# Selective scan on turned blocks: GpSimd scales the blocks for the state two ahead in front of its additions

## The chip, the cores and the metric

The kernel runs on one core of a Trainium2 chip. The metric is the device time of one execution in microseconds, the median of several runs. The engines are TensorE (PE), VectorE (DVE), ScalarE (ACT), GpSimd (POOL) and SyncE (SP); each runs its own instructions in order, and they meet through semaphores only.

## The reference

A decoder of four layers over `x` of 4 x 256 tokens of 256 features. Each layer adds attention, cross attention and a feed-forward part to `x`, behind a layer norm. The change lies in the "attention" of the last layer, which is a selective state-space scan over 512 channels and 16 states:

```python
xz = x @ W_in
xp, z = jnp.split(xz, 2, axis=-1)
xc = jax.nn.silu(conv3(xp) + conv_b)            # depthwise, along the sequence
x_dbl = xc @ W_x                                # dt_in, Bm (16 columns), Cm (16 columns)
dt = jax.nn.softplus(dt_in @ W_dt + b_dt)
A = -jnp.exp(A_log)                             # 512 channels x 16 states

def step(h, ins):
    u_t, dt_t, B_t, C_t = ins
    dA = jnp.exp(dt_t[:, :, None] * A)
    h = dA * h + dt_t[:, :, None] * B_t[:, None, :] * u_t[:, :, None]
    y_t = jnp.einsum('bds,bs->bd', h, C_t)
    return (h, y_t)
...
y = (y + xc * D) * jax.nn.silu(z)
return y @ W_out
```

## The kernel before

The program is a row of stages, each written by hand for every engine; no scheduler moves anything. All engines but SP end a stage together. The stage that matters is `L3Attn`, the selective scan.

**Tiling.** The 1024 tokens are two halves `h` of 512 tokens. A block is 128 channels by 512 tokens (float32). For each half there are 16 states `s` and 4 channel blocks `i`: 128 items `n`, `items[n] = (h, s, i)`. Counted over both halves the states are `S` = 0 to 31, and item `m = 4 S + i`.

**What a state needs.** With tokens on partitions ("turned"), B and C are one value per partition.
- `dtuT[h]` holds dt times u turned, as four token blocks `b`. For state `S` each token block is scaled by its column of B into `scaled[S % 2]`: blocks 0 and 1 by ACT (L2569), blocks 2 and 3 by POOL (L2604). `scaled` has two buffers, so the scaling for `S` waits until PE has read the buffer for `S - 2` (signal "m bu").
- `product(m)` (L2288): PE turns the scaled blocks back, four transposes per item, into one of three PSUM banks. It waits for all scalings of the state and for the scan of item `m - 3`.
- ACT makes the decays `a` for each item (L2562, an exponential; ring of four).
- DVE scans each item along the tokens (L2434: one input is the decay in SBUF, the other PE's product in PSUM) into `st`, a ring of six.
- `turn_states(m)` (L2300): PE turns the scanned item into the PSUM banks 4 to 7, one per token block. It waits until the state before has been taken out of these banks.
- Take: each token block of the turned state, times its column of C, is summed over the states into `acc[h]`. DVE takes blocks 0 and 1 with its own addition (L2443; L2445 for the first state of a half). ACT takes blocks 2 and 3 (L2580) into `part`, a ring of three, and POOL adds them to `acc[h]` (L2598). For the first state of a half ACT writes `acc` itself and POOL adds nothing.

**Order.** All engines walk the same steps `n` from -22 to 148. In step `n` PE makes `product(n + 1)` and, in the steps with `n % 4` of 1 and 2, turns two items of the state five steps back. DVE scans item `n - 1`; the takes of state `S` stand in steps `4 S + 7` and `4 S + 8`. The front of the second half (input products L2330, convolution L2452 to L2457, silu, row and column products L2338 and L2345, softplus with ACT's logarithm and exponential L2465 to L2535, the turning of dt times u L2362 and L2541) is spread over the steps 5 to 54, its softplus over 30 to 50. The gates (z products L2370, copies L2551, silu L2555) are in steps 55 to 60 and 90 to 95, the output sums (L2381 to L2421) and the output products (L2393, L2428) of the first half in 72 to 87; those of the second half stand behind the last item.

**POOL's list** has a loop of its own over `S`, shown below: at each turn first the two additions of state `S`, then the two scalings for state `S + 2`. `p.wait_ge` waits for a count on a named signal.

Of the kernel before, what the change touches and what calls it, by code (L numbers as in the profile page):

```python
# [12 lines left out]
ALU = mybir.AluOpType  # L13
# [3 lines left out]
B, S, D, NT = 4, 256, 256, 8  # L17
# [277 lines left out]
class WeightWork:  # L295
# [173 lines left out]
    def pool(self, p):  # L469
        sig, L, e = self.sig, self.lanes, p.e  # L470
        for _ in range(36):
            yield
        cv, sv = (L[:, c:c + 2048].rearrange("p (g n) -> p g n", n=128) for c in (2048, 0))
        p.wait_ge(sig["ctx scale"], 1)
        p.wait_ge(sig["int8 turned"], 4)
        e.tensor_tensor(sv, cv, self.f_rc.unsqueeze(2).to_broadcast([128, 16, 128]), ALU.mult).then_inc(*sig.up("ctx scaled"))
# [1757 lines left out]
class L3Attn:  # L2234
# [347 lines left out]
    def pool(self, p):  # L2582
        sig, e = self.sig, p.e
        for xp in self.xp:
            for c in (0, 257):
                e.memset(xp[:, :, c:c + 1], 0.0).then_inc(*sig.up("m edges"))
        for a in self.a:
            for c in (0, 256):
                e.memset(a[:, c:c + 1], 0.0).then_inc(*sig.up("m edges"))
        for S in range(-2, 32):  # L2590
            if S >= 0 and S % 16:
                h = S // 16
                for j, b in enumerate(self.BY_ACT):
                    k = len(self.BY_ACT) * (S - 1 - h) + j
                    acc = self.acc[h][:, b, :]
                    p.wait_ge(sig["m taken act"], len(self.BY_ACT) * S + j + 1)
                    p.wait_ge(sig["m added"], k - len(self.BY_ACT) + 1)
                    e.tensor_tensor(acc, acc, self.part[k % 3], ALU.add).then_inc(*sig.up("m added"))  # L2598
            if S + 2 < 32:
                h, s = divmod(S + 2, 16)  # L2600
                for b in (2, 3):
                    p.wait_ge(sig["m kept"], self.number["turn", h, 3] + 1)
                    p.wait_ge(sig["m bu"], 4 * S + 4)
                    e.tensor_scalar(self.scaled[S % 2][:, b, :], self.dtuT[h][:, b, :], self.BC[h][:, b, s:s + 1], None,  # L2604
                                    ALU.mult).then_inc(*sig.up("m scaled pool"))


class L3Cross:
# [1072 lines left out]
```

## Time and profile before

| | us |
|---|---|
| median of 3 runs | 2499.41 (2495.97 to 2501.86) |
| profiled execution, its own time | 2497.36 |
| its span, first to last instruction | 2495.2 |
| busy in the span: PE, DVE, ACT, POOL | 1947, 1530, 1172, 1028 |

The profile's page shows the busy time of each engine, the chain of work that ended last (followed back from the last instruction to what released it), and the costliest groups of instructions by line. Busy shares over the whole span are means over stages of different kinds, so the stage is read by itself: by the busy times of a stretch and by the timeline, which gives for each instruction its start, its duration, its engine and line, and the idle time ahead of it with the engine and line that ended that idle. Equal instructions that follow each other are drawn into one row with their count; the duration is then that of all of them.

### The profile page before, as it was taken

The page shows a single profiled execution, that of the slowest core. Times are in us where ns is not written, and L with a number is a line of the kernel's source. Part 1 is how long each engine was busy: PE and PEld are TensorE (multiplying, and loading weights), DVE is VectorE, ACT ScalarE, POOL GpSimd, SP SyncE. Part 2 cuts the span into 40 slices and gives each one's busy share as a digit, 9 for nine tenths or more (in the row PEclk, how much of TensorE's full clock was granted, in tenths as well). Part 3 has the DMA queues.
Part 4 walks back from the last instruction along what each step waited for, and adds up shares of the span by engine and source line. Part 5 has one row for each costly group of instructions (what it writes and reads, how often), then busy time and mean ns, then how long its engine had stood idle before and what let it go on. Part 6 is the DMA issues. An engine that isn't in the chain of part 4 may idle for free.

```text
span 2495.2 us, 37851 instructions
## 1 busy us (share of the span) xinstructions
PE 1947.0 (78%) x13204; PEld 1451.6 (58%) x13281; DVE 1530.2 (61%) x4044; ACT 1172.0 (47%) x2531; POOL 1028.0 (41%) x1500
## 2 busy tenths in 40 slices
PE   6999957999956999655654554459999999997991
PEld 4888834666624555422543444437878888775661
DVE  4867476466665556465655444457888888775333
ACT  2356736344447343275644524316555555553330
POOL 3247831022131112100533433436676767764444
PEclk9999978999958899856866777789999999998996
DMA  6124410000000300000000000041111111106543
GB/s 249 43 93 135 162 68 1 2 2 1 28 1 1 147 2 2 36 1 0 1 1 0 1 0 0 1 162 39 48 46 39 56 39 39 59 22 221 110 138 103
DMA packets 57693, 130.93 MB, mean 52 GB/s; under 512 B 6657, under 2 KB 23553, under 8 KB 55521
## 3 DMA queue, kind: packets, MB, share of 16 engines
q1 hardware_dynamic: 52656, 115.80, 13.5%
q0 software_dynamic: 4560, 12.46, 2.3%
q8 instruction: 107, 1.75, 0.3%
q14 instruction: 82, 0.66, 0.1%
q10 hardware_dynamic: 288, 0.26, 0.0%
HBM read 100.31 MB, written 26.08 MB: 51 GB/s over the span
## 4 chain that ended last, share of the span: by engine, by line
PE 40%; issue 13%; POOL 8%; DVE 7%; ACT 4%; DMA 1%; SPq 0%; POOLq 0%; DVEq 0%; ACTq 0%
PE ps L2727 4%; POOL W L2604 4%; PE ps L2749 3%; PE ps L2773 3%; PE ps L3179 3%; PE ps L2781 2%; PE ps L2718 2%; PE ps L2709 2%; PE ps L2710 2%; PE ps L1072 2%; PE ps L1112 2%; PE ps L2737 2%; PE ps L2790 1%; PE ps L1139 1%; PE ps L1092 1%
## 5 line engine op out<-in xcount | busy, mean ns | idle before, releaser
L2288 PE MATMUL ps<-C,W 128*128 128x128 f32 x512 | 107.0, 375 | 197.7 <-issue 153.5
L2434 DVE TENSOR_TENSOR_SCAN K<-W,ps 128x512 f32<-128x512 f32 x128 | 152.4, 1211 | 162.1 <-PE ps L2288 135.4
L2288 PEld LDWEIGHTS ps<-C,W 128*128 128x128 f32 x512 | 90.7, 200 | 216.0 <-issue 211.2
L3037 POOL TENSOR_TENSOR K<-K 128x512 f32<-128x512 f32 x128 | 145.1, 1134 | 146.8 <-DVE K L2834 146.7
L1305 ACT ACTIVATE K<-ps 128x768 f32<-128x768 f32 (+1 forms) x128 | 110.7, 865 | 152.7 <-PE ps L1112 150.9
L2977 ACT ACTIVATE K<-ps,K 128x256 f32<-128x256 f32 x128 | 60.8, 475 | 213.5 <-DVE K L2818 213.5
L237 POOL TENSOR_SCALAR Z<-Z 128x1 f32<-128x1 f32 x80 | 19.0, 237 | 326.4 <-DVE Z L232 326.4
L2829 DVE TENSOR_SCALAR K<-ps,K 128x128 f32<-128x128 f32 x384 | 130.9, 404 | 27.0 <-POOL K L3054 26.5
L1350 POOL CAST K<-K 128x8 bf16<-128x8 f32 x64 | 15.0, 234 | 290.5 <-issue 156.5
L2727 PE MATMUL ps<-K 128*128 128x256 f32 x512 | 131.8, 380 | 0.7 <-ACT K L2996 0.7
L1256 DVE TENSOR_REDUCE K<-ps 128x2 f32<-128x256 f32 x192 | 98.0, 552 | 41.7 <-PE ps L1092 40.4
L2818 DVE TENSOR_REDUCE K<-ps 128x2 f32<-128x512 f32 x128 | 87.9, 687 | 52.4 <-PE ps L2710 52.0
L2604 POOL TENSOR_SCALAR W<-K 128x512 f32<-128x512 f32 x64 | 99.5, 1568 | 46.6 <-ACT K L2541 45.8
L729 POOL TENSOR_TENSOR K<-K 128x512 f32<-128x512 f32 x64 | 66.7, 1042 | 103.9 <-DVE K L677 103.8
L2580 ACT ACTIVATE K<-ps,K 128x512 f32<-128x512 f32 x62 | 41.9, 680 | 136.9 <-PE ps L2300 136.7
L1112 PE MATMUL ps<-K 32*128 32x256 bf16 (+1 forms) x1536 | 96.2, 258 | 0.8 <-ACT K L1305 0.8
L2773 PE MATMUL ps<-W,K 128*128 128x512 bf16 x352 | 88.2, 385 | 8.1 <-DMA W<-split_weights 5.3
L2598 POOL TENSOR_TENSOR W<-W,K 128x512 f32<-128x512 f32 x30 | 37.9, 1283 | 133.4 <-ACT K L2580 133.4
L2727 PEld LDWEIGHTS ps<-K 128*128 128x128 f32 x512 | 87.3, 190 | 7.6 <-ACT K L2990 1.0
L2562 ACT ACTIVATE W<-K 128x510 f32<-128x510 f32 x128 | 90.5, 711 | 0.1
L1239 ACT ACTIVATE K<-ps 128x512 bf16<-128x512 f32 (+1 forms) x80 | 44.7, 560 | 96.5 <-PE ps L1072 58.4
L2749 PE MATMUL ps<-W,C 128*128 128x256 bf16 x720 | 88.2, 273 | 0.0
(526 smaller groups left out, 5864.0 us busy)
## 6 DMA issues: line engine op xcount, KB each, us to landing
W<-split_weights SPq DMA_DIRECT2D x32, 768.0 KB, 4.3
split_weights<-W SPq DMA_DIRECT2D x40, 384.0 KB, 2.6
W<-in_m SPq DMA_DIRECT2D x32, 256.0 KB, 4.6
results<-K SPq DMA_DIRECT2D x63, 128.0 KB, 2.4
W<-split_weights SPq DMA_DIRECT2D x1, 5376.0 KB, 16.9
W<-in_wproj SPq DMA_DIRECT2D x16, 256.0 KB, 3.0
W<-in_m SPq DMA_DIRECT2D x32, 128.0 KB, 5.6
W<-split_weights SPq DMA_DIRECT2D x1, 3072.0 KB, 20.6
```

Of the source, the lines that this page charges most:

```text
L1112: m = t.e.matmul(self.probabilities_bank(b, j, k), y[:, k * 128:k * 128 + 128], x[:, q0:256], start=i == 0 and not self.causal(b), stop=i ...
L1256: m = e.tensor_reduce(to[:, :, i:i + 1], banks.rearrange("p (j k) -> p j k", j=2)[:, :, c0:c1], AX.X, ALU.max, negate=True)
L1305: e.activation(to, made, ACT.Exp, scale=self.SCALE).then_inc(*self.up("exp"))
L2288: o = t.e.transpose(self.ps[1 + m % 3][:, b * 128:(b + 1) * 128], self.scaled[S % 2][:, b, i * 128:(i + 1) * 128], self.g.ident)
L2434: e.tensor_tensor_scan(self.st[m % 6], self.a[m % 4], ps[1 + m % 3][:, :], 0.0, ALU.mult, ALU.add).then_inc(*sig.up("m scan"))
L2562: e.activation(self.a[n % 4].rearrange("p (b n) -> p b n", b=2)[:, :, 1:256], self.dt[h][:, i, :].rearrange("p (b n) -> p b n", b=2)[:, :, ...
L2604: e.tensor_scalar(self.scaled[S % 2][:, b, :], self.dtuT[h][:, b, :], self.BC[h][:, b, s:s + 1], None, ALU.mult).then_inc(*sig.up("m scale ...
L2727: m = e.matmul(ps[6][:, 0:256], V[:, k, (i // 2) * 128:(i // 2 + 1) * 128], T[:, k * 256:(k + 1) * 256], start=k == 0, stop=k == 1)
L2749: m = e.matmul(ps[7][:, a * 256:(a + 1) * 256], self.o8[n % 3][:, i * 256 + a * 128:i * 256 + (a + 1) * 128], W[:, p * 512 + i * 256:p * 5 ...
L2773: m = e.matmul(bk[:, :], xs[:, cross, k, (j - 1) * 128:j * 128], W[:, p * 512:(p + 1) * 512], start=k == 0 and p == 0, stop=k == 1 and p == 2)
L2829: m = e.tensor_scalar(o[:, hs], ps[2 + u % 2][:, hs], mv[:, h, 0:1], r[:, h:h + 1], ALU.subtract, ALU.mult)
L3037: e.tensor_tensor(Pv, Pv, st[:, 4:6].unsqueeze(2).to_broadcast([128, 2, 256]), ALU.mult).then_inc(*sig.up("x scaled"))
```

## The change

In POOL's loop the two blocks change places and the additions go one turn later. A turn `S` now first scales for state `S + 2`, then adds state `S - 1`; the loop has one turn more. The waits of every instruction and the instructions themselves are the same.

```diff
-        for S in range(-2, 32):
-            if S >= 0 and S % 16:
-                h = S // 16
-                for j, b in enumerate(self.BY_ACT):
-                    k = len(self.BY_ACT) * (S - 1 - h) + j
-                    acc = self.acc[h][:, b, :]
-                    p.wait_ge(sig["m taken act"], len(self.BY_ACT) * S + j + 1)
-                    p.wait_ge(sig["m added"], k - len(self.BY_ACT) + 1)
-                    e.tensor_tensor(acc, acc, self.part[k % 3], ALU.add).then_inc(*sig.up("m added"))
+        for S in range(-2, 33):
             if S + 2 < 32:
                 h, s = divmod(S + 2, 16)
                 for b in (2, 3):
                     ...
                     p.wait_ge(sig["m bu"], 4 * S + 4)
                     e.tensor_scalar(self.scaled[S % 2][:, b, :], self.dtuT[h][:, b, :], self.BC[h][:, b, s:s + 1], None,
                                     ALU.mult).then_inc(*sig.up("m scaled pool"))
+            if S >= 1 and (S - 1) % 16:
+                h = (S - 1) // 16
+                for j, b in enumerate(self.BY_ACT):
+                    k = len(self.BY_ACT) * (S - 2 - h) + j
+                    acc = self.acc[h][:, b, :]
+                    p.wait_ge(sig["m taken act"], len(self.BY_ACT) * (S - 1) + j + 1)
+                    p.wait_ge(sig["m added"], k - len(self.BY_ACT) + 1)
+                    e.tensor_tensor(acc, acc, self.part[k % 3], ALU.add).then_inc(*sig.up("m added"))
```

POOL's list at the start of the stage, before. Rows name the line, the operation, the memories (W and K are two areas of SBUF) and the count; `TENSOR_SCALAR` is the scaling (L2604 before, L2596 now), `TENSOR_TENSOR` the addition (L2598 before, L2605 now):

```order
L2589 MEMSET W 128x1 x8
L2604 TENSOR_SCALAR W<-K 128x512 x6
L2598 TENSOR_TENSOR W<-W,K 128x512 x2
L2604 TENSOR_SCALAR W<-K 128x512 x2
L2598 TENSOR_TENSOR W<-W,K 128x512 x2
```

The same place now:

```order
L2589 MEMSET W 128x1 x8
L2596 TENSOR_SCALAR W<-K 128x512 x10
L2605 TENSOR_TENSOR W<-W,K 128x512 x2
L2596 TENSOR_SCALAR W<-K 128x512 x2
L2605 TENSOR_TENSOR W<-W,K 128x512 x2
```

The first additions (state 1) stood behind the scalings for states 0 to 2; now they stand behind those for states 0 to 4, and so the list goes on: behind each pair of additions comes the scaling that was two pairs later before. POOL's list at the end of the stage, before:

```order
L2598 TENSOR_TENSOR K<-K 128x512 x2
L2604 TENSOR_SCALAR W<-K 128x512 x2
L2598 TENSOR_TENSOR K<-K 128x512 x2
L2604 TENSOR_SCALAR W<-K 128x512 x2
L2598 TENSOR_TENSOR K<-K 128x512 x4
```

And now:

```order
L2596 TENSOR_SCALAR W<-K 128x512 x2
L2605 TENSOR_TENSOR K<-K 128x512 x2
L2596 TENSOR_SCALAR W<-K 128x512 x2
L2605 TENSOR_TENSOR K<-K 128x512 x2
L2596 TENSOR_SCALAR W<-K 128x512 x2
L2605 TENSOR_TENSOR K<-K 128x512 x8
```

Before, the additions of two states stood behind the last scaling; now those of four do. The lists of PE, DVE, ACT and SP are the same before and after.

## Rows read from the trace of the kernel before

**Rows 1.** the page's part 4: shares of the chain that ended last, by line

```profile
PE ps L2727 4%; POOL W L2604 4%; PE ps L2749 3%; PE ps L2773 3%; PE ps L3179 3%; PE ps L2781 2%; PE ps L2718 2%; PE ps L2709 2%; PE ps L2710 2%; PE ps L1072 2%; PE ps L1112 2%; PE ps L2737 2%; PE ps L2790 1%; PE ps L1139 1%; PE ps L1092 1%
```

**Rows 2.** busy us of a stretch: PE, PEld, DVE, ACT, POOL; granted clock; DMA

```profile
1207.10:1612.00 404.90, 207.39 (x1115) 180.65 (x1113) 202.73 (x219) 182.87 (x286) 162.39 (x116) 0.73 0.00 0
```

**Rows 3.** timeline, one loop turn: start, us, engine, line, idle and its releaser

```profile
1571.62 2.49 POOL L2598 TENSOR_TENSOR K<-K 128x512 f32<-128x512 f32 x2 [7.51 <-ACT K L2580]
...
1574.08 3.10 POOL L2604 TENSOR_SCALAR W<-K 128x512 f32<-128x512 f32 x2
...
1577.28 2.80 PE L2288 MATMUL ps<-C,W 128*128 128x128 f32 x12 [6.47 <-issue]
...
1583.31 2.49 POOL L2598 TENSOR_TENSOR K<-K 128x512 f32<-128x512 f32 x2 [6.13 <-ACT K L2580]
```

**Rows 4.** timeline of POOL: additions of states 1, 3, 6, 11, 14, 17, 20, 23, 30

```profile
1207.13 2.94 POOL L2598 TENSOR_TENSOR W<-W,K 128x512 f32<-128x512 f32 x2 [11.59 <-ACT K L2580]
...
1231.96 2.50 POOL L2598 TENSOR_TENSOR W<-W,K 128x512 f32<-128x512 f32 x2 [5.91 <-ACT K L2580]
...
1269.13 2.49 POOL L2598 TENSOR_TENSOR W<-W,K 128x512 f32<-128x512 f32 x2 [7.97 <-ACT K L2580]
...
1345.80 2.49 POOL L2598 TENSOR_TENSOR W<-W,K 128x512 f32<-128x512 f32 x2 [7.58 <-ACT K L2580]
...
1394.69 2.49 POOL L2598 TENSOR_TENSOR W<-W,K 128x512 f32<-128x512 f32 x2 [6.97 <-ACT K L2580]
...
1426.46 2.50 POOL L2598 TENSOR_TENSOR K<-K 128x512 f32<-128x512 f32 x2 [10.04 <-ACT K L2580]
...
1474.18 2.50 POOL L2598 TENSOR_TENSOR K<-K 128x512 f32<-128x512 f32 x2 [9.55 <-ACT K L2580]
...
1521.87 2.49 POOL L2598 TENSOR_TENSOR K<-K 128x512 f32<-128x512 f32 x2 [6.13 <-ACT K L2580]
...
1607.43 2.49 POOL L2598 TENSOR_TENSOR K<-K 128x512 f32<-128x512 f32 x2 [5.90 <-ACT K L2580]
```

**Rows 5.** timeline of DVE, state 16 to state 17, scaled blocks ready early

```profile
1418.70 0.75 DVE L2445 TENSOR_SCALAR K<-ps,K 128x512 f32<-128x512 f32 x1 [0.43 <-PE ps L2300]
...
1426.12 0.72 DVE L2443 SCALAR_TENSOR_TENSOR K<-ps,K 128x512 f32<-128x512 f32 x1
```

**Rows 6.** timeline, state 9: softplus on DVE, logarithm on ACT, the next scan

```profile
1307.64 0.67 DVE L2473 TENSOR_TENSOR C<-C 128x512 f32<-128x512 f32 x1
...
1310.85 0.63 ACT L2530 ACTIVATE C<-C 128x512 f32<-128x512 f32 x1 [7.59 <-DVE C L2470]
...
1314.55 1.22 DVE L2434 TENSOR_TENSOR_SCAN K<-W,ps 128x512 f32<-128x512 f32 x1 [2.00 <-ACT W L2562]
```

**Rows 7.** timeline of ACT, states 13 and 14: gate copies, table load, first decay after it

```profile
1369.49 0.60 ACT L2551 ACTIVATE C<-ps 128x512 f32<-128x512 f32 x1 [8.56 <-PE ps L2370]
...
1372.16 0.60 ACT L2551 ACTIVATE C<-ps 128x512 f32<-128x512 f32 x1 [0.85 <-PE ps L2370]
...
1377.20 1.28 ACT L2555 ACT_TABLE_LOAD   x1
...
1381.99 0.72 ACT L2562 ACTIVATE W<-K 128x510 f32<-128x510 f32 x1
```

**Rows 8.** timeline: DVE and POOL at work at the same time

```profile
1189.88 6.78 DVE L2434 TENSOR_TENSOR_SCAN K<-W,ps 128x512 f32<-128x512 f32 x6 [6.46 <-PE ps L2288]
...
1192.43 3.10 POOL L2604 TENSOR_SCALAR W<-K 128x512 f32<-128x512 f32 x2 [0.81 <-PE ps L2288]
...
1202.85 0.75 DVE L2457 SCALAR_TENSOR_TENSOR K<-K,C 128x512 f32<-128x512 f32 x1
...
1207.11 1.83 DVE L2457 SCALAR_TENSOR_TENSOR K<-K,C 128x512 f32<-128x512 f32 x1
```

**Rows 9.** timeline of PE: the same transposes at two speeds

```profile
1566.79 1.91 PE L2300 MATMUL ps<-C,K 128*128 128x128 f32 x8
...
1609.24 1.97 PE L2300 MATMUL ps<-C,K 128*128 128x128 f32 x16 [2.61 <-DVE K L2443]
```

## The prediction

> **What bounds the kernel now.** I read the page's chain first. Over the whole span it is spread thin, yet one GpSimd (POOL) line stands second in it, line 2604, the scaling that the change moves [rows 1]. So I went to the stage that this line belongs to, the selective scan, and asked for its busy times: between the first addition of state 1 and the last one of state 31 lie 404.9 us, and no engine fills them. TensorE (PE) is busy 207, VectorE (DVE) 203, ScalarE (ACT) 183, POOL 162, and the granted clock is 0.73 [rows 2]. A stage in which all are half idle is bound by a ring of waits.
>
> The timeline shows the ring [rows 3]. State 27's first addition starts at 1571.62, released by ACT's take. Both additions last 2.49. At once the two scalings of state 29 run, 3.10. PE starts on state 29's products at 1577.28, after 6.47 idle, and ACT can take state 28 only behind PE's turns that stand after those products, so the next addition comes at 1583.31: 11.69 for the turn. In it POOL's 5.6 us are serial: PE, DVE and ACT wait while it works. The scaling needs nothing that the addition makes. It stands behind it only because POOL runs in order.
>
> **The change, part by part.** POOL does the same 64 scalings and 60 additions; only the order moves. The additions of a state now stand behind the scaling for the state three later. That scaling waits for the products of its buffer's former state, which PE makes a whole state ahead, so the ring take, addition, scaling, product is cut. The additions are covered in turn: the take that reuses a part buffer comes a state later. No DMA is passed; POOL issues none here.
>
> What is late next? In a regular state (four scans, no other pieces) I price each engine. DVE: scans follow each other every 6.78/6 = 1.13 [rows 8], takes last about 0.72 [rows 5]: 4 x 1.13 + 2 x 0.72 = **6.0 us**. POOL: 2.49 + 3.10 = 5.6 [rows 3]. ACT: eight instructions of about 0.7 [rows 7], 5.6 at most. PE: four turns' worth of 4 transposes, 16 in 1.97 at the higher clock [rows 9], and as many for products, 4.0. DVE is last, by little. The nearest row is state 17, whose scaled blocks were ready early already in this trace because state 16 has no additions: from DVE's take of state 16 at 1418.70 to that of 17 at 1426.12 are **7.4** [rows 5], and that state carries two output-sum pieces besides. So 6.0 is for bare states, 7.4 for those with two such pieces.
>
> Now the stretches between the additions in [rows 4], one by one.
> - States 2 and 3 (1207.13 to 1231.96, 24.8): convolutions on DVE and a silu with table loads on ACT come last; I count no gain.
> - States 4 to 6: 37.2 now. Floor 18, plus 2.4 for the front's remaining products and its first short DVE pieces, an estimate between 0 and 7. Gain 16.8.
> - States 7 to 11 (softplus of the second half): 76.7 now. Here a chain of its own binds. In state 9, DVE starts the softplus at 1307.64, ACT's logarithm starts at 1310.85, the next scan at 1314.55 [rows 6], 6.9 us; around it three scans and two takes, 4.8: 11.7. States 8 and 10 lack one ACT piece of 0.6 [rows 6, 7]: 11.1 each. State 7 lacks that and three DVE operations of 0.67: 9.1. State 11 has only these three on top of 6.0: 8.0. Sum 51.0, gain 25.7.
> - States 12 to 14 (gates): 48.9 now. State 12 takes 6.5. In 13 four gate products go through one bank, each behind ACT's copy of the one before, 2.67 from copy to copy (1369.49 to 1372.16) [rows 7]: four rounds and a turn, 11.3. In 14, table load to first decay is 1381.99 - 1377.20 = 4.8 [rows 7], then that decay, three scans and a take, 4.8: 9.6. Gain 21.5.
> - States 15 to 17: 31.8 now, 6.0 + 6.0 + 7.4 after: 12.4.
> - States 18 to 20, with sum and output pieces like those of state 17: 47.7 now, 3 x 7.4 after: 25.4.
> - States 21 to 23, the second half's gates, one round already in 21: 47.7 now, 7.0 + 10.1 + 10.4 = 27.5 after: 20.2.
> - States 24 to 30, regular: 85.6 now, 7 x 6.0 after: 43.6.
> - State 31 and the last sums wait for takes, not for scalings: nothing.
>
> Together 165.6 us.
>
> Against this stands one cost that the old order hid. DVE and POOL have so far worked mostly in turns; now they overlap all the time. Beside a POOL addition one convolution operation took 1.83 us where it takes 0.75 alone, 1.08 more, while six scans ran unslowed beside a pair of scalings [rows 8]. The convolution and softplus operations read two blocks from SBUF, the scans and takes one block and PSUM. The scaling now falls due just as a softplus or convolution group begins: seven groups, two POOL scalings each, 14 x 1.08 = **15 us**. The bounds are 0 (the scans' row) and 14 x 1.56 = 22, every scaling waited for in full (1.55 each from the pair's 3.10).
>
> The Trainium skill (SBUF — State Buffer, section "Who interferes with whom") says that a VectorE instruction with two SBUF inputs contends with a GpSimd instruction that reads SBUF, the later one blocking until the other ends, and that one with at most one SBUF input does not. The two rows above agree with it on both sides. By the rule in full the cost would be the upper bound, 22 us; the sum keeps the 15 of the row.
>
> Gain 165.6 - 15 = 150.6. The profiled execution took 2497.4 us (span 2495.2), 2.0 under the median of 2499.4. 2497.4 - 150.6 = 2346.8; against the median **2348 us**.
>
> **Rivals.**
> 1. PE stays at the lower clock in the stage. The same eight transposes took 1.91 at the lower level (1.2 GHz) and half of 1.97 at the higher (2.4 GHz) [rows 9]. In a regular state the path is then take, turn 1.91, product 0.93 (2.80 for 12, [rows 3]), turn 1.91, with 2.6 ahead of it: 7.4 in place of 6.0, 1.4 x 10 states = 14. In states 17 to 20 PE itself becomes last, about 5 more each, 20. Sum +34: 2382. For it: the granted clock of 0.73 in the stage. Against it: what lowers it there are idles of 6 us, and after one of 2.61 PE still ran at the higher level [rows 9]; the new gaps come to about 1.4.
> 2. The irregular states keep their times, because some wait in ACT's or PE's order that POOL hides today comes last there. Only states 15 to 20 and 24 to 30 gain: 12.4 + 25.4 + 43.6 = 81: 2418. For it: softplus and gates are chains through three engines, and I have followed them. Against it: in [rows 6, 7] the waits named are DVE's and PE's own.
> 3. DVE and POOL exclude each other for every instruction, scans and takes too, each waiting for the other in full. POOL's four instructions then lengthen every state. From about 1.6 us each on (6.0 + 4 x 1.6 = 12.4, against 12.2 for a regular state now) nothing is gained, and above it the softplus states lose. At 1.9: regular states +1.4 x 9, softplus 11.1 + 7.6 against 15.3, +3.4 x 5, sums and outputs -0.9 x 3: +27, **2526, slower**. Against it: the scans beside scalings [rows 8].
> 4. The change doesn't do what it says: the early scaling is released so late, by the products of its buffer's former state, that POOL is as late as before. Then 2499. Against it: in [rows 8] such a scaling starts 0.81 after POOL was free, released by those products a whole state ahead of its use.
>
> **How the numbers follow.** Forecast 0.69, rival 1 0.15, rival 2 0.09, rival 3 0.03, rival 4 0.04. The forecast's own spread: cover of the cost 0 to 22 (-15, +7), states 4 to 6 (-2, +5), hand-overs of 0.2 in some 29 states (+6): 2326 to 2368. With rival 1 and its mixtures up to +34 and those +18, the range is 2325 to 2402; outside lie rivals 2 to 4 (0.16) and the tails (0.04). About 0.2% is what a measurement can tell from no change: faster 0.93 (forecast, rivals 1 and 2), same 0.04 (rival 4), slower 0.03 (rival 3).
>
> **What the new profile would show.** POOL's scaling should start on a wait for PE, not behind an addition. The regular states at the end should come every 6 us with DVE nearly full, the stretch of [rows 2] should fall from 405 to about 254 us with the same busy times but for the softplus and convolution groups, whose DVE operations should be stretched by about 1 us each beside a scaling. PE's turns should be near 1.0, not 1.9. The prediction is wrong if products still start behind 3 us of POOL, if regular states stay over 9 us, or if scans are stretched beside POOL.

## The result, and the profile after

| | before | changed |
|---|---|---|
| median of 4 runs, us | 2500.33 (2495.97 to 2501.86) | **2326.35** (2322.23 to 2326.85) |
| ratio to before, 95% interval | | 0.9303 (0.9287 to 0.9319) |
| profiled execution: own time, span | 2497.36, 2495.2 | 2326.22, 2324.1 |
| mean granted clock over the span | 0.880 | 0.911 |

The kernel is faster by 174 us; 2348 was forecast, 22 too many. The profiled executions differ by 171.1, and all of it lies in the scan stage. The busy times of the changed kernel between the same two points as in [rows 2], first addition of state 1 to the additions of state 31 (columns as there):

```profile
1208.20:1440.90 232.70, 175.84 (x1108) 142.50 (x1108) 198.05 (x218) 181.12 (x284) 158.13 (x113) 0.90 0.00 1
```

The stretch is 232.70 long in place of 404.90. DVE, ACT and POOL are busy as long as before, within 5 us. PE is busy for 32 us less, at a granted clock of 0.90 in place of 0.73: the same work, most of it at the higher level. Behind the stretch both kernels need the same 883.2 us (2495.2 - 1612.0 and 2324.1 - 1440.9). On the page's chain that ended last, the scaling had 4% [rows 1]; L2596 now has 2%, of a shorter span:

```profile
PE ps L2727 4%; PE ps L2749 3%; PE ps L2773 3%; PE ps L3179 3%; PE ps L2781 2%; PE ps L2718 2%; PE ps L2709 2%; PE ps L2710 2%; POOL W L2596 2%; PE ps L1072 2%; PE ps L2737 2%; PE ps L1112 2%; PE ps L2790 2%; PE ps L1139 1%; POOL K L2605 1%
```

A regular state of the changed kernel, in the timeline: DVE's four scans and two takes, and POOL's list, where [rows 3] showed one turn of the old loop:

```profile
1402.80 0.72 DVE L2443 SCALAR_TENSOR_TENSOR K<-ps,K 128x512 f32<-128x512 f32 x1
...
1403.44 3.43 DVE L2434 TENSOR_TENSOR_SCAN K<-W,ps 128x512 f32<-128x512 f32 x3
...
1405.20 1.04 PE L2300 MATMUL ps<-C,K 128*128 128x128 f32 x8
1405.47 3.10 POOL L2596 TENSOR_SCALAR W<-K 128x512 f32<-128x512 f32 x2 [0.17 <-PE ps L2288]
...
1406.79 0.72 DVE L2443 SCALAR_TENSOR_TENSOR K<-ps,K 128x512 f32<-128x512 f32 x1
...
1407.43 1.21 DVE L2434 TENSOR_TENSOR_SCAN K<-W,ps 128x512 f32<-128x512 f32 x1
...
1408.54 2.52 POOL L2605 TENSOR_TENSOR K<-K 128x512 f32<-128x512 f32 x2
1408.56 0.72 DVE L2443 SCALAR_TENSOR_TENSOR K<-ps,K 128x512 f32<-128x512 f32 x1
```

DVE has no idle time: from take to take (1402.80 to 1408.56) are 5.76 us, the length of every state from 25 to 30. POOL scales for a later state while DVE scans, and its wait of 0.17 is on PE's product, not on an addition. PE's turn of eight takes 1.04; it was 1.91 [rows 9]. The view of the waits of the stage names that new order (waiting line, what for, us in total, times, longest):

```profile
POOL W L2596 <- PE ps L2288: 54.1, 28, 5.8
...
DVE K L2434 <- ACT W L2562: 23.9, 14, 4.0
```

Where the time went, by state. A stretch runs from the start of ACT's first take (L2580) of one state to that of another; for states 2 to 30 these are the two rows

```profile
1205.87 0.69 ACT L2580 ACTIVATE K<-ps,K 128x512 f32<-128x512 f32 x1 [1.41 <-PE ps L2300]
...
1435.07 1.26 ACT L2580 ACTIVATE K<-ps,K 128x512 f32<-128x512 f32 x2 [2.05 <-PE ps L2300]
```

| states | before | forecast, without the 15 us | changed | swap alone (below) |
|---|---|---|---|---|
| 2, 3 | 24.83 | 24.8 | 21.42 | 21.87 |
| 4 to 6 | 37.17 | 20.4 | 20.88 | 23.72 |
| 7 to 11 (softplus) | 76.69 | 51.0 | 51.24 | 53.62 |
| 12 to 14 (gates) | 48.87 | 27.4 | 28.28 | 28.77 |
| 15 to 17 | 31.77 | 19.4 | 18.29 | 19.23 |
| 18 to 20 | 47.73 | 22.2 | 21.26 | 21.26 |
| 21 to 23 (gates) | 47.68 | 27.5 | 28.00 | 28.01 |
| 24 to 30 | 85.56 | 42.0 | 39.83 | 39.83 |
| sum | 400.30 | 234.7 | 229.20 | 236.31 |

These stretches are a finer measure than the whole time. The changed kernel beside the experiments (medians 2323.56 and 2325.59, ratios 0.9317 and 0.9305) showed each stretch within 0.05 us of the column "changed", while state 1's first take began anywhere between 1193 and 1209 us in the runs of this document, which are nearly alike up to there.

### The profile page after: what moved, and what is told of

It reads as the page before. It is cut to its first block, busy times and chain, and to the rows that moved or that the text cites. A ratio compares the mean times of both kernels' runs of the same rounds, so it can differ in the third digit from the quotient of the medians.

```text
span 2324.1 us, 37928 instructions
## 1 busy us (share of the span) xinstructions
PE 1925.5 (83%) x13281; PEld 1413.7 (61%) x13281; DVE 1526.2 (66%) x4044; ACT 1170.6 (50%) x2531; POOL 1029.8 (44%) x1500
## 4 chain that ended last, share of the span: by engine, by line
PE 44%; DVE 9%; ACT 6%; POOL 5%; issue 5%; DMA 1%; SPq 0%; POOLq 0%; DVEq 0%; ACTq 0%
PE ps L2727 4%; PE ps L2749 3%; PE ps L2773 3%; PE ps L3179 3%; PE ps L2781 2%; PE ps L2718 2%; PE ps L2709 2%; PE ps L2710 2%; POOL W L2596 2%; PE ps L1072 2%; PE ps L2737 2%; PE ps L1112 2%; PE ps L2790 2%; PE ps L1139 1%; POOL K L2605 1%
## 5 line engine op out<-in xcount | busy, mean ns | idle before, releaser
L2434 DVE TENSOR_TENSOR_SCAN K<-W,ps 128x512 f32<-128x512 f32 x128 | 151.1, 1205 | 32.0 <-ACT W L2562 23.9
L2977 ACT ACTIVATE K<-ps,K 128x256 f32<-128x256 f32 x128 | 60.6, 474 | 213.3 <-DVE K L2818 213.3
L2596 POOL TENSOR_SCALAR W<-K 128x512 f32<-128x512 f32 x64 | 101.4, 1597 | 104.8 <-PE ps L2288 57.5
L2288 PE MATMUL ps<-C,W 128*128 128x128 f32 x512 | 87.1, 306 | 51.8 <-DVE K L2434 29.4
L2288 PEld LDWEIGHTS ps<-C,W 128*128 128x128 f32 x512 | 65.9, 157 | 75.1 <-DVE K L2434 41.7
L2773 PE MATMUL ps<-W,K 128*128 128x512 bf16 x384 | 95.1, 385 | 6.0 <-DMA W<-split_weights 5.0
L702 ACT ACTIVATE K<-ps,K 128x256 f32<-128x256 f32 x64 | 30.2, 472 | 123.8 <-DVE K L654 123.6
L3460 POOL DMA_INDIRECT K<-token_rows,K x63 | 59.8, 949 | 62.1 <-PE ps L3190 58.5
```

The costliest lines, as they stand in the source:

```text
L2288: o = t.e.transpose(self.ps[1 + m % 3][:, b * 128:(b + 1) * 128], self.scaled[S % 2][:, b, i * 128:(i + 1) * 128], self.g.ident)
L2434: e.tensor_tensor_scan(self.st[m % 6], self.a[m % 4], ps[1 + m % 3][:, :], 0.0, ALU.mult, ALU.add).then_inc(*sig.up("m scan"))
L2773: m = e.matmul(bk[:, :], xs[:, cross, k, (j - 1) * 128:j * 128], W[:, p * 512:(p + 1) * 512], start=k == 0 and p == 0, stop=k == 1 and p == 2)
```

## The experiments

**The swap alone.** The change does two things: the scaling goes ahead of the addition, and the addition goes one turn back. Here the blocks change places and the additions stay in their turn.

```diff
 for S in range(-2, 32):
+    if S + 2 < 32:
+        h, s = divmod(S + 2, 16)
+        for b in (2, 3):
...
+            e.tensor_scalar(self.scaled[S % 2][:, b, :], ...
     if S >= 0 and S % 16:
...
             e.tensor_tensor(acc, acc, self.part[k % 3], ALU.add).then_inc(*sig.up("m added"))
-    if S + 2 < 32:
...
-            e.tensor_scalar(self.scaled[S % 2][:, b, :], ...
```

> One half of the edit alone: the scaling for state S + 2 stands ahead of the additions, but those of the same state S, not of the state before. Theory (the gain comes from taking the additions out of the ring from take to product): the ring now reaches over two states. Take, addition 0.77 later, additions 2.49, scalings 3.10, product 0.1 later make 6.5, and from that product to the take behind it are 5.3 (1577.28 to 1582.54 before); 11.8 over two states is 5.9 a state, against 5.76 that DVE alone gives. So 2326 to 2332 us, regular states 5.8 to 5.9. Rival (the additions must also stand a turn later, since POOL, waiting for ACT's take, holds back the next scaling): regular states near 9, half of the gain, about 2410 us.

Measured 2330.91 (2325.72 to 2335.81), ratio 0.9364 (0.9341 to 0.9387); the stretches stand in the table. Regular states take 5.76, as in the changed kernel: the theory came out, and the rival's 9 did not. The rival's mechanism is there in the earlier states: the turn's delay of the additions is worth 7.1 us, all of it up to state 17, where takes come late. POOL's timeline in this kernel, behind the first take of state 5 and then in a regular state:

```profile
1235.38 2.51 POOL L2605 TENSOR_TENSOR W<-W,K 128x512 f32<-128x512 f32 x2 [3.93 <-ACT K L2580]
1237.86 3.10 POOL L2596 TENSOR_SCALAR W<-K 128x512 f32<-128x512 f32 x2
...
1415.71 2.51 POOL L2605 TENSOR_TENSOR K<-K 128x512 f32<-128x512 f32 x2 [0.15 <-ACT K L2580]
1418.20 3.10 POOL L2596 TENSOR_SCALAR W<-K 128x512 f32<-128x512 f32 x2
```

Behind an addition that waits 3.93 for a take, the next scaling still stands in line; in regular states the addition waits 0.15, and no time is lost against the changed kernel.

**The old order with PE kept busy.** How much of the gain is PE's clock? This is the kernel before, with 40 more transposes of a constant into an unused bank in each state from 24 on, where PE idled.

```diff
+            if n >= 95 and n + 1 < self.N and n % 4 == 3:
+                t.wait_ge(sig["m kept"], self.number["z", 1, 3] + 1)
+                for _ in range(40):
+                    e.transpose(ps[0][:, 0:128], g.ident, g.ident)
```

> The kernel before, with TensorE kept busy in its idle: ahead of the first product of the states 24 to 31 it makes 40 transposes of the identity into a PSUM bank that nothing reads. It shows how much of the gain came from TensorE's clock, which in the kernel before falls to the lower level after 6.5 us of idle. Theory (the ring is the cause, the clock a part of it): with the clock up, 12 products take 1.5 in place of 2.8 and eight turns 1.0 in place of up to 1.9; the ring is 0.77 + 2.49 + 3.10 + 0.1 + 3.9 = 10.4 in place of 12.2, and the seven states from 24 to 30 take 73 us in place of 85.6; the whole 2488 us. Rival (the clock alone is the cause): regular states near 6 to 7, 2455 us. Rival (the clock plays no part): 12.2 a state, 2500 us.

Measured 2475.11 (2469.43 to 2485.10), ratio 0.9929 (0.9906 to 0.9952). Up to state 23 every state is as before; states 24 to 30 take 71.49 in place of 85.56, 10.21 each, at a granted clock of 1.00 in place of 0.70. The timeline of PE there:

```profile
1562.37 1.04 PE L2300 MATMUL ps<-C,K 128*128 128x128 f32 x8
...
1563.24 4.53 PE L2399 MATMUL ps<-C 128*128 128x128 f32 x40
...
1569.93 1.50 PE L2288 MATMUL ps<-C,W 128*128 128x128 f32 x12 [2.16 <-issue]
```

The 12 transposes of the product take 1.50 where they took 2.80 [rows 3], the eight of a turn 1.04. So 14.07 of the 45.73 us that the change gained in these states, 31%, can be had from the clock alone with POOL's order as it was. The other 31.66, or 69%, came only with the new order. The split counts the clock first, and holds for these seven states; no run cuts the ring and holds the clock down, or fills PE in the states before.

**Every scaling twice.** The changed kernel, with each of POOL's scalings made first into a spare buffer.

```diff
+                    p.wait_ge(p.own, p.n)
+                    p.step(e.tensor_scalar(self.spare, self.dtuT[h][:, b, :], self.BC[h][:, b, s:s + 1], None,
+                                           ALU.mult).then_inc(p.own, 1))
                     e.tensor_scalar(self.scaled[S % 2][:, b, :], ...
```

> The changed kernel with each of POOL's scalings made twice, the first time into a spare buffer: 3.1 us more of POOL work a state. If DVE bounds the regular states at 5.76 and POOL has 0.15 of slack beside it (3.10 + 2.52 = 5.62), POOL becomes the bound at 8.7 and every state shorter than that rises to it: states 24 to 30 take 61 us in place of 39.8, the others with 5.3 to 7.3 gain 1.5 to 3.4 each, the states of the softplus and of the gates stay; 2326 + 38 = 2364 us. If POOL were off the path with room, 2326 us. If POOL stood in a ring as in the kernel before, each state would rise by 3.1: 2420 us.

2353.32, in one execution. The last four of the seven states alternate between 9.7 and 7.5, 8.6 in the mean, which is POOL's cycle. The first two still run on blocks that were scaled ahead (5.27 and 6.58), so states 24 to 30 take 55.61, less than the 61 expected. States 18 to 20 kept their 21.3 against the expectation, and state 17 took 13.80 in place of 7.26; states 2 to 31 together took 31.4 more than in the changed kernel, where 38 were expected. POOL and ACT in that kernel's timeline:

```profile
1436.51 2.54 POOL L2608 TENSOR_TENSOR K<-K 128x512 f32<-128x512 f32 x2
...
1445.15 2.54 POOL L2608 TENSOR_TENSOR K<-K 128x512 f32<-128x512 f32 x2
1446.49 0.69 ACT L2580 ACTIVATE K<-ps,K 128x512 f32<-128x512 f32 x1 [3.04 <-POOL K L2608]
```

From addition to addition are 8.64: POOL is full, and ACT's take waits for it. In the changed kernel POOL needs 5.62 in 5.76. The change leaves POOL hardly any room: 0.14 us a regular state.

**DVE shorter.** The reverse: the second of DVE's two takes cut to one column (so that part of the sum over the states is left out).

```diff
-                    m = e.scalar_tensor_tensor(acc, ps[4 + b][:, :], col, acc, ALU.mult, ALU.add)
+                    w = 512 if b == 0 else 1
+                    m = e.scalar_tensor_tensor(acc[:, 0:w], ps[4 + b][:, 0:w], col, acc[:, 0:w], ALU.mult, ALU.add)
```

> The changed kernel with DVE's second take cut from 512 columns to one (but for the first state of each half), so that block 1 of the sums is left out; DVE saves about 0.5 us a state. Theory (DVE bounds the regular states, POOL stands right behind it): regular states fall only from 5.76 to POOL's 3.10 + 2.52 = 5.62 and its hand-overs, 5.65; states 24 to 30 39.2 in place of 39.8. If DVE were the bound with nothing near it: 5.25 a state, 36.8. If another ring bounded them: 5.76, no change. The irregular states lose up to 0.5 each; the whole 2318 to 2324 us.

2308.75, in one execution. Its stage, states 2 to 31, took 226.48 against 234.27 of the changed kernel; the rest lies outside of it, as state 1 began 12.8 earlier than there and the part behind the stage took some 3 longer. Regular states took 5.23, not 5.65, and states 24 to 30 36.18: the case "nothing near it" came out (36.8), and not the theory (39.2):

```profile
1394.08 3.09 POOL L2597 TENSOR_SCALAR W<-K 128x512 f32<-128x512 f32 x2
...
1394.63 0.72 DVE L2444 SCALAR_TENSOR_TENSOR K<-ps,K 128x512 f32<-128x512 f32 x1
...
1396.39 0.19 DVE L2444 SCALAR_TENSOR_TENSOR K<-ps,K 128x1 f32<-128x1 f32 x1
1396.50 3.43 DVE L2434 TENSOR_TENSOR_SCAN K<-W,ps 128x512 f32<-128x512 f32 x3
...
1399.64 3.09 POOL L2597 TENSOR_SCALAR W<-K 128x512 f32<-128x512 f32 x2
1399.85 0.73 DVE L2444 SCALAR_TENSOR_TENSOR K<-ps,K 128x512 f32<-128x512 f32 x1
```

A take of one column starts the next scan after 0.11 (1396.39 to 1396.50) in place of 0.64 (1402.80 to 1403.44 above), and the state is shorter by that 0.53 (5.23 in place of 5.76): DVE is what bounds a regular state. POOL's scalings come every 5.56, so POOL falls 0.33 behind in each state and lives on what it had made ahead. By this it would bound them at about 5.6 in a longer row of such states, an estimate from the 5.56; the seven here are too few to show it.

**DVE and POOL side by side.** The disputed cost by itself. Nothing of the reference is computed: DVE runs ten operations of one kind on 128x512 float32, alone or beside eight of POOL's additions or eight of its scalings.

> The disputed cost by itself: nothing of the reference is computed. In ten phases DVE runs ten equal operations of 128 x 512 float32 while POOL runs eight additions or eight scalings of that size: two-input operations out of SBUF alone, beside additions, beside scalings; a one-input scalar operation beside both; scans (SBUF and PSUM) beside both; two-input operations with one input in PSUM beside both; at last POOL alone. Theory A (every POOL instruction holds DVE's two-input SBUF operations off in full): beside either, a DVE operation of 0.69 or 0.75 waits up to 1.26 or 1.56, mean near 1.3 to 2.2, and POOL waits as long in turn. Theory B (only POOL's additions, which read two blocks, hold them off; scalings cost little): 1.0 more on some beside additions, at most 0.3 beside scalings. Scans and operations on PSUM keep 1.21 and 0.73 by both.

The timeline (L47, L49, L51: two blocks from SBUF; L53, L55: one block from SBUF; L57, L59: scans with one input in PSUM; L61, L63: a take's form, with one input in PSUM):

```profile
3.29 6.72 DVE L47 SCALAR_TENSOR_TENSOR vo<-va,col,vb 128x512 f32<-128x512 f32 x10 [0.77 <-POOL po L79]
10.04 14.75 DVE L49 SCALAR_TENSOR_TENSOR vo<-va,col,vb 128x512 f32<-128x512 f32 x10
10.16 13.43 POOL L27 TENSOR_TENSOR po<-pa,pb 128x512 f32<-128x512 f32 x8 [6.99 <-DVE vo L47]
24.83 8.88 DVE L51 SCALAR_TENSOR_TENSOR vo<-va,col,vb 128x512 f32<-128x512 f32 x10
24.98 13.68 POOL L30 TENSOR_SCALAR po<-pa,pcol 128x512 f32<-128x512 f32 x8 [1.39 <-DVE vo L49]
...
38.77 12.00 DVE L53 TENSOR_SCALAR vo<-va 128x512 f32<-128x512 f32 x10 [5.05 <-POOL po L30]
50.80 5.07 DVE L55 TENSOR_SCALAR vo<-va 128x512 f32<-128x512 f32 x10
...
65.01 11.22 DVE L57 TENSOR_TENSOR_SCAN vo<-va,ps 128x512 f32<-128x512 f32 x10 [9.14 <-POOL po L30]
76.26 11.22 DVE L59 TENSOR_TENSOR_SCAN vo<-va,ps 128x512 f32<-128x512 f32 x10
...
111.22 9.79 POOL L27 TENSOR_TENSOR po<-pa,pb 128x512 f32<-128x512 f32 x8
121.10 12.33 POOL L30 TENSOR_SCALAR po<-pa,pcol 128x512 f32<-128x512 f32 x8
```

Ten DVE operations on two SBUF blocks take 6.72 alone and 14.75 beside additions: 8.0 more for eight additions, 1.0 each, the price read in [rows 8]. Beside scalings they take 8.88: 0.27 for each scaling. POOL pays too: 3.64 more for eight additions, 1.35 for eight scalings. Ten scans take 11.22 beside either and ten takes 6.68, and POOL's lists beside them last as long as alone (9.80 and 12.34 beside the scans). DVE ran neither alone here, but all 128 scans of the kernel before and of the changed one last 1.19 to 1.22 us, whatever POOL does. So Theory B came out.

**ACT's decays ahead of its other pieces.** With the ring cut, DVE's longest wait in the stage is for ACT's decays (23.9 us, above), which stand behind the softplus pieces in ACT's list. The changed kernel with ACT's decays, scalings and takes written first in each step; then the same in steps 27 to 57 alone, where the softplus is. In the diffs ACT's loop is written as two parts of a step: `pieces` (front and gates) and `steady` (decay, scalings, takes).

```diff
 for n in range(self.FIRST, self.LAST):
-    for part in (pieces, steady):
+    for part in (steady, pieces):
         part(n)
```

> A version on top of the change: in each step ACT makes the scan's decay, its scalings and its takes ahead of the second half's front and gate pieces (copies, logarithm, exponential, silu with their table loads), not behind them. In the changed kernel DVE's scans still wait 23.9 us for ACT's decays in 14 waits, nearly all in the softplus and silu states. Theory (these states are bound by the decay that stands behind ACT's table loads): states 7 to 10 lose 1.5 to 2 us each, states 3, 14 and 22 about 1 to 2 each, the stage 8 to 12 us, 2316 us where the change gives 2326. Rival (ACT is late anyway, since the pieces only move behind and hold the next decay): no change within 3 us.

> The changed kernel once more, unedited, on the chip of the other runs here, so that the versions stand against it in the same rounds: 0.930 of the kernel before, the stretch from state 1 to state 30 within 1 us of 229.2.

```diff
 for n in range(self.FIRST, self.LAST):
-    for part in (pieces, steady):
+    for part in ((steady, pieces) if 27 <= n < 58 else (pieces, steady)):
         part(n)
```

> The changed kernel, with ScalarE's decays, scalings and takes written ahead of its pieces of the softplus in steps 27 to 57 alone (states 7 to 14), the order of the changed kernel everywhere else. With this order in all steps states 7 to 11 took 45.8 us in place of 51.2, but the first states (+1.5), states 4 to 6 (+1.6) and states 21 to 23 (+1.6) gave part of it back. Theory: each loss lies where its own pieces lie, so the softplus states keep their 5.4 and the others are as in the changed kernel: states 1 to 31 some 229 us in place of 234.3, the whole time some 5 us (0.2%) under the changed kernel's, about 2321. Rival: the losses follow from the earlier states running ahead, so that they come back behind the softplus: states 1 to 31 stay within 2 us of 234.3, and the time within 2 us of the changed kernel's.

> The changed kernel once more, on the chip of the run with the softplus order, so that both stand against the same runs of before: 2322 to 2328 us, ratio 0.930, states 1 to 31 in 234.3 us.

The first: 2327.74 (2319.62 to 2330.20), beside the changed kernel's 2323.56 (2318.07 to 2333.04): no gain that the medians show, where the theory had 10 us. Its softplus states took 45.84 in place of 51.24, and states 2 and 3 19.14 in place of 21.42, but state 1 lost 1.46, states 4 to 6 1.59, and 21 to 23 1.56; in all, states 1 to 31 are 2.5 us shorter, where the theory had 8 to 12. The second: 2323.54 (2317.31 to 2326.84) beside 2325.59 (2315.00 to 2327.45), ratio 0.9315 (0.9298 to 0.9333) beside 0.9305 (0.9282 to 0.9328), which tells the two not apart. States 7 to 11 took 43.69, but 12 to 14 took 32.10 in place of 28.28; states 2 to 31 (the stretch that the expectation counts from 1) took 230.81 in place of 234.27, between the theory's 229 and the rival's 232.3. ACT's copy of the last turned block in that run, where state 1 began 5.37 earlier, and then in the changed kernel:

```profile
1294.82 0.60 ACT L2541 ACTIVATE K<-ps 128x512 f32<-128x512 f32 x1 [3.76 <-PE ps L2362]
```

```profile
1303.74 0.60 ACT L2541 ACTIVATE K<-ps 128x512 f32<-128x512 f32 x1 [1.24 <-PE ps L2362]
```

Counted from state 1, ACT comes to it some 6 us earlier, waits longer and starts it 3.55 earlier. Half of the 7.55 us won in the softplus is given back, 3.82 of it in the states 12 to 14 behind: the rival's mechanism, at half its size. Neither version is measurably faster than the changed kernel.

## Why the prediction was right, and which term was off

**The ring.** Right: with the new order the stage is 172 us shorter, and the scaling now starts on PE's product. Part of that is the clock that rose with it, 31% in the last seven states. The swap alone gives 164.0 of the 171.1 us of states 2 to 30; the later additions give the rest.

**What is late next.** Right for the regular states: DVE, "by little". 5.76 in place of 6.0, since scans follow each other at 1.12 and takes at 0.64; POOL at 5.62 is next. Cutting DVE by 0.53 shortened the state by 0.53, and doubling the scalings made POOL the bound.

**The 15 us for DVE beside POOL: the term that was mis-sized.** The prediction put it as 14 scalings x 1.08. The lines of the softplus in the changed kernel, mean of eight each (busy us, mean ns):

```profile
L2465 DVE SCALAR_TENSOR_TENSOR C<-K 128x512 f32<-128x512 f32 x8 | 6.5, 817 | 12.2 <-ACT K L2524 12.2
L2470 DVE SCALAR_TENSOR_TENSOR C<-C 128x512 f32<-128x512 f32 x8 | 6.1, 763 | 0.3
L2475 DVE SCALAR_TENSOR_TENSOR K<-K,C 128x512 f32<-128x512 f32 x8 | 5.5, 692 | 0.3
...
L2596 POOL TENSOR_SCALAR W<-K 128x512 f32<-128x512 f32 x64 | 101.4, 1597 | 104.8 <-PE ps L2288 57.5 <-ACT K L2541 47.3
```

Against the kernel before (5.5 in each of these three, 99.5 for the scalings) DVE lost 1.6 us in the softplus, 1.07 of it in one operation beside an addition; the two operations stretched beside a scaling lost 0.28 each, not the "about 1 us" that the prediction said the new profile would show. In the convolutions DVE lost nothing in sum: two operations beside scalings took 1.06 in place of 0.75, but the 1.83 of before is gone. POOL's 64 scalings lost 1.9. The row behind the 1.08 was an addition's, and the step carried it over to scalings, whose own price is 0.27. The lower bound of that term, 0, was much nearer than the value taken. This term makes most of the miss: without it the sum was 165.6, against 171.1 measured.

**The range.** 2326.35 lies at the lower edge of the 2326 to 2368 stated as the forecast's own spread, and that was partly luck. The terms listed for it reach down by 15 and 2, to 2331, and up to 2366; the 5 below stand on no term. What filled them, states 2 and 3 and a lower floor of DVE, was not foreseen.

**The other 5.5 us.** States 2 and 3 were counted at nothing and gave 3.4: there, too, the scaling stood in the ring, and the swap alone gave 3.0 of it. States 15 to 20 and 24 to 30 gave 4.2 more than forecast, most of it by the lower floor of DVE (0.24 in each of 13 states). Against that the irregular stretches were 0.2 to 0.9 longer each. In the stretch of softplus the working was near (51.0 and 51.24). Among single states behind it, it was less so: states 22 and 23 were forecast at 10.1 and 10.4 and took 14.31 and 6.82; state 14, forecast at 9.6, took 11.24: one of ACT's takes stands behind the silu, and PE's turns wait 4.36 for it:

```profile
1322.58 0.67 ACT L2580 ACTIVATE K<-ps,K 128x512 f32<-128x512 f32 x1
...
1323.39 1.94 PE L2300 MATMUL ps<-C,K 128*128 128x128 f32 x8 [4.36 <-ACT K L2580]
```

**The rivals.** PE at the lower clock: the regular states run at the higher level (granted clock 1.00, turns of 1.04); behind a long idle, as in the row above, a turn still takes 1.94. That the clock counts was sound all the same, since it made 31% of the gain in states 24 to 30. Irregular states keeping their times: they fell from 76.69 to 51.24 and from 48.87 to 28.28. DVE and POOL excluding each other wholly: scans and takes are untouched. The early scaling released too late: it does wait for PE's products, 28 times in the view above, but they wait for it only once, 4.0 us, where in the kernel before they waited 41.1 in five waits named in the profile.

**The rule that was weighed.** The Trainium skill (SBUF — State Buffer, section "Who interferes with whom") has a VectorE instruction with two SBUF inputs and a GpSimd instruction that reads SBUF shut each other out, the later one waiting for the whole of the other. The side-by-side run agrees nearly for additions: 14.75 us, where 6.72 and 9.79 one behind the other would make 16.5. It does not agree for scalings: both lists were done in 14 us, where one behind the other they would take 19.05. The measurement decides, and by it the 22 us that the rule would give were further off than the 15.

## What to carry to other kernels

When no engine fills a stage, follow one turn of the loop from wait to wait, and look for work that an in-order engine does behind an instruction that it does not depend on. Price contention by the very pair of operations that will meet, measured side by side; the price of a neighbouring pair was four times too high here. And after a ring is cut, add up every engine per turn: DVE's 5.76 and POOL's 5.62 us tell that shortening DVE alone can gain little in a long row of regular states before POOL is the bound.

## What the runs showed of the hardware

GpSimd's addition and its scaling on the same shape weigh very differently on DVE: 1.0 against 0.27 us for each beside operations on two SBUF blocks, although the scaling is the longer one (1.56 us alone against 1.27). DVE's operation on a single SBUF block is slowed as well, from 5.07 for ten beside scalings to 12.00 beside additions. The additions read two blocks and the scalings one, but no run took apart whether that makes the difference.
